# A gated delta-rule block: the scan with states as moving operands and block-diagonal stationaries placed by DMA

## What was changed

The operands are swapped in the scan: the state (`sp16`) and `u` (`uc`) are now the moving side as they are, and the keys, queries, P and inverse are the block-diagonal stationary side. These blocks (`kqb`, `tblk`, `kjb`, `pblk`, one buffer each, and `gk` of the gram product, two) are placed by DMA into buffers that were zeroed once. ScalarE issues the DMAs of `gk`, SyncE the others. The state is split with a parity mask, in two halves of two groups; the values are turned once for each chunk and their bias is a matmul; the output is turned (`dve_o_turn`) instead of the remainder. The first group's state product moves ahead of the gram product, and `pe_w2` waits for half of its input at a time.

```diff
-        def dve_key_blocks(dve, a, k, r, first=False):
...
-        def dve_s_blocks(dve, c, r):
...
+        def gram_blocks(eng, a, k, r):
+            if r == 0:
+                eng.wait_ge(kn_split, a + 1)
+            if r >= 2:
+                eng.wait_ge(*ra.on_filled(f"G{r - 2}{KT - 1}", a))
+            for q in range(Q4):
+                for hh in range(HH):
+                    hp = slice(q * C + hh * E, q * C + (hh + 1) * E)
+                    eng.dma_start(gk[hp, r % 2, hh, :, :, q, :].rearrange("p z u t -> p (z u) t"),
+                                 kq[hp, k, r, 0, :, :, :].rearrange("p z g (b t) -> p (z g b) t", t=C)
+                                 ).then_inc(gk_loaded[r % 2], 16)
+
+        def sp_kq_blocks(sp, c, k, r):
+            sp.wait_ge(u_filled, c * G4 + r)
+            for q, hp in quads():
+                sp.dma_start(kqb[hp, :, :, :, q, :].rearrange("p w z u t -> p (w z u) t"),
+                             kq[hp, k, r, :, :, :, :].rearrange("p w z g (b t) -> p (w z g b) t", t=C)
+                             ).then_inc(kqb_loaded, 16)
+
+        def sp_t_blocks(sp, c, r):
+            if r % RH == 0:
                 sp.wait_ge(tl_split, c * LQ + r // RH + 1)
                 sp.sem_inc(sp_passed, 1)
-                sp.wait_ge(u_filled, floor0(c * G4 + r - 1))
...
+            sp.wait_ge(u_filled, c * G4 + r)
+            for q, hp in quads():
+                sp.dma_start(tblk[hp, :, :, q, :].rearrange("p z u i -> p (z u) i"),
+                             tt[hp, :, r, :, :].rearrange("p z u i -> p (z u) i")).then_inc(tblk_loaded, 16)
+
+        def sp_pk_blocks(sp, c, k, r):
+            sp.wait_ge(kj_ready, c * G4 + r + 1)
+            sp.sem_inc(sp_passed, 1)
+            sp.wait_ge(so_done, c * G4 + r)
+            for q, hp in quads():
+                sp.dma_start(kjb[hp, :, :, q, :].rearrange("p z u t -> p (z u) t"),
+                             kj[hp, r % 2, :, :, :].rearrange("p z u t -> p (z u) t")).then_inc(kjb_loaded, 16)
+            sp.wait_ge(p_ready, c * G4 + r + 1)
+            for q, hp in quads():
+                sp.dma_start(pblk[hp, :, :, q, :].rearrange("p z u i -> p (z u) i"),
+                             pt[hp, k, r, :, :, :].rearrange("p z u i -> p (z u) i")).then_inc(pblk_loaded, 16)
...
+        def sp_chunk(sp, c, k, t=True, a=True, o=True, load=True):
+            sp_kq_blocks(sp, c, k, 0)
+            sp_pk_blocks(sp, c, k, 0)
+            if t:
+                sp_load_a(sp, c + 2)
+            if o:
+                sp_store(sp, c - 2, k)
+            if o:
+                sp_stored(sp, c - 2)
+            if load:
+                sp_load_d(sp, c, k)
+            sp_t_blocks(sp, c, 0)
+            for r in range(1, G4):
+                sp_kq_blocks(sp, c, k, r)
+                sp_t_blocks(sp, c, r)
+                sp_pk_blocks(sp, c, k, r)
...
+        def pe_ks(pe, c, r):
+
+            pe.wait_ge(kqb_loaded, (c * G4 + r + 1) * 16 * Q4)
+            pe.wait_ge(s_ready, c * 2 + r // 2 + 1)
+            pe.wait_ge(o_turned, floor0(c * G4 + r - 1))
+            for u in range(ku):
+                ins = mm3(xbank[r % 2][:, u * C:(u + 1) * C],
+                          lambda z: kqb[:, 0, z, u, :, :].rearrange("p q t -> p (q t)"),
+                          lambda z: sp16[:, z, r, u, :, :].rearrange("p h e -> p (h e)"), u == 0, u == ku - 1, True)
+            ins.then_inc(ks_done, 1)
...
+            for u in range(ku):
+                s = (ku + u) * C
+                ins = mm3(xbank[r % 2][:, s:s + C],
+                          lambda z: kqb[:, 1, z, u, :, :].rearrange("p q t -> p (q t)"),
+                          lambda z: sp16[:, z, r, u, :, :].rearrange("p h e -> p (h e)"), False, True, True)
             ins.then_inc(u_filled, 1)
...
+        def pe_s_and_o(pe, c, r):
+
+            pe.wait_ge(kjb_loaded, (c * G4 + r + 1) * 16 * Q4)
+            pe.wait_ge(u_ready, c * G4 + r + 1)
...
+            pe.wait_ge(pblk_loaded, (c * G4 + r + 1) * 16 * Q4)
...
             if a:
                 act_keys_high(act, c + 1, 1 - k)
                 act_beta(act, c + 1)
+                gram_blocks(act, c + 1, 1 - k, 0)
+                gram_blocks(act, c + 1, 1 - k, 1)
+            act_r(act, c, 0)
```

More of the change, by code:

```diff
@@ L163, in gated_delta_block @@
         tt = regI[:, 2 * part:3 * part].bitcast(F16).rearrange("p (r z l i) -> p z r l i", r=G4, z=2, i=C)
-        tblk = [sb("tblk0", [P, 2, UN, Q4, C], F16)[:, :, :, :, :],
-                regI[:, 3 * part:4 * part].bitcast(F16).rearrange("p (z u q i) -> p z u q i", z=2, q=Q4, i=C)]
+        tblk = sb("tblk", [P, 2, UN, Q4, C], F16)
+        pblk = regI[:, 3 * part:4 * part].bitcast(F16).rearrange("p (z u q i) -> p z u q i", z=2, q=Q4, i=C)
+        kqb = sb("kqb", [P, 2, 2, ku, Q4, C], F16)
+        kj = sb("kj", [P, 2, 2, ku, C], F16)
+        kjb = sb("kjb", [P, 2, ku, Q4, C], F16)
         bl = sb("bl", [P, LQ, C])
@@ L278, in last_lanes, with quads @@
             return capped(c + 2, CHUNKS)
-        def sp_t_blocks(sp, c):
-            for r in range(G4):
+        def quads():
+            return [(q, slice(q * C, (q + 1) * C)) for q in range(Q4)]
+        def gram_blocks(eng, a, k, r):
[9 more added lines that the diff above has]
+                                 ).then_inc(gk_loaded[r % 2], 16)
@@ L329, in pe_project @@
                 pe.wait_ge(*ra.on_free(n, a))
+                if w == "v":
+                    for z in range(2):
+                        nc.tensor.matmul(ra.bank(n)[:, :], bias_rows[:, z, 2, g * P:(g + 1) * P], ones_row[:, :],
+                                         start=z == 0, stop=False)
                 for t in range(KT):
                     ins = mm3(ra.bank(n)[:, :], lambda z: wqkv[:, z, wi, t, g * P:(g + 1) * P],
-                              lambda z: hf[:, z, t, :], t == 0, t == KT - 1)
+                              lambda z: hf[:, z, t, :], t == 0 and w != "v", t == KT - 1)
                 ins.then_inc(ra.filled(n), 1)
@@ L370, in pe_gram @@
                 for b in range(BG):
[L371 to L374, removed]
-                ins.then_inc(ra.filled(n), 1)
[L377 to L388, removed]
+                    for hh in range(HH):
+                        s = (b * HH + hh) * 2 * C
+                        ins = mm3(ra.bank(n)[:, s:s + 2 * C],
+                                  lambda z: gk[:, r % 2, hh, z, g * BG + b, :, :].rearrange("p q t -> p (q t)"),
+                                  lambda z: kq[:, k, r, :, z, g, b * C:(b + 1) * C], True)
+                ins.then_inc(ra.filled(n), 1)
+        def pe_ks(pe, c, r):
[7 more added lines that the diff above has]
+            ins.then_inc(ks_done, 1)
         def pe_u(pe, c, r):
-            pe.wait_ge(tb_loaded[r % 2], (c * RH + r // 2 + 1) * 16 * Q4)
+            pe.wait_ge(tblk_loaded, (c * G4 + r + 1) * 16 * Q4)
             pe.wait_ge(r_ready, c * G4 + r + 1)
-            pe.wait_ge(ublk_ready, c * G4 + r)
             for b in range(BG):
@@ L397, in pe_u @@
                     for hh in range(HH):
[L398 to L401, removed]
-            ins.then_inc(u_filled, 1)
[L404 to L422, removed]
@@ new lines, in pe_u @@
+            ins.then_inc(u_filled, 1)
+        def pe_s_and_o(pe, c, r):
+            pe.wait_ge(kjb_loaded, (c * G4 + r + 1) * 16 * Q4)
+            pe.wait_ge(u_ready, c * G4 + r + 1)
+            for u in range(ku):
+                s = (r % 2 * ku + u) * C
+                mm3(state[r // 2][:, s:s + C], lambda z: kjb[:, z, u, :, :].rearrange("p q t -> p (q t)"),
+                    lambda z: uc[:, r % 2, z, u, :], False, True, True)
+            pe.wait_ge(pblk_loaded, (c * G4 + r + 1) * 16 * Q4)
+            for u in range(ku):
+                for hh in range(HH):
+                    s = (ku + u) * C + hh * E
+                    ins = mm3(xbank[r % 2][:, s:s + E],
+                              lambda z: pblk[:, z, u * HH + hh, :, :].rearrange("p q t -> p (q t)"),
+                              lambda z: uc[:, r % 2, z, u, hh * E:(hh + 1) * E], False, True, True)
+            ins.then_inc(so_done, 1)
@@ L425, in add_row @@
         def add_row(out_, which):
-            nc.tensor.matmul(out_, ones_row[:, :], bias_rows[:, 0, which, :], start=True, stop=False)
-            nc.tensor.matmul(out_, ones_row[:, :], bias_rows[:, 1, which, :], start=False, stop=False)
+            nc.tensor.matmul(out_, ones_row[:, 0:P], bias_rows[:, 0, which, :], start=True, stop=False)
+            nc.tensor.matmul(out_, ones_row[:, 0:P], bias_rows[:, 1, which, :], start=False, stop=False)
         def pe_out_proj(pe, d, h):
@@ L506, in pe_chunk @@
                 pe_beta(pe, c + 1)
+            pe_ks(pe, c, 0)
             if d:
@@ L605, in act_norms @@
                 nc.scalar.activation(sdk[:, g, :], ra.bank(n)[:, 0:G4 * 8], ACT.Sqrt).then_inc(ra.act_read(n), 1)
-        def act_values(act, a, k):
-            for g in range(KT):
-                n = f"v{g}"
```

(135 more changed lines are left out.)

299 lines of the change are left out of this document (133 added, 166 removed).

## The computation

```python
def block(x):                               # x: 16 x 512 x 256
    h = rmsnorm(layernorm(x), ln1_scale)
    q, k, v = h @ wq + bq, h @ wk + bk, h @ wv + bv   # 16 heads of 16
    k = k / (norm(k) + 1e-6)
    beta = sigmoid(h @ wbeta + bbeta)
    for t in range(512):                    # S: 16 x 16 for each sequence and head
        S = S + beta[t] * outer(v[t] - S @ k[t], k[t])
        o[t] = S @ q[t]
    a = o @ wo + bo + layernorm(x)
    x = x + a + gelu(rmsnorm(a, ln2_scale) @ w1 + b1) @ w2 + b2
    y = layernorm(x)
    return x + y @ weight.T + y.reshape(..., 4, 64).sum(-2) @ disha
```

## Baseline

| what | value |
|---|---|
| time, median of 3 runs | 2112.35 us (2111.2 to 2115.43) |
| the profiled execution: time, span | 2112.32 us, 2110.6 us |
| busy: VectorE (DVE), TensorE (PE), GpSimd (POOL), ScalarE (ACT) | 1683.7, 1346.3, 1180.0, 740.6 us |
| L890 DVE `kqm<-kq,par_col`, x256 | 109.6 us |
| L896 DVE `kblk<-kq,quad_col`, x256 | 94.9 us |
| window 1018 to 1090 us: DVE, PE, POOL busy | 61.18, 41.22, 61.56 us |
| window 1090 to 1143 us: DVE, PE, POOL busy | 41.79, 41.34, 11.94 us |
| DMA packets; those under 512 bytes | 299654; 272162 |

### One profiled run, no edit

The page is one execution under the profiler, slowest core; times in us unless marked ns, Lnnn a source line. Parts: engine busy times, 40 slices in busy tenths (PEclk is TensorE's granted clock), DMA queues, the critical chain, the costliest instruction groups (busy, mean ns, idle before and its releaser), DMA issues.

```text
span 2110.6 us, 45115 instructions
## 1 busy us (share of the span) xinstructions
PE 1346.3 (64%) x17829; PEld 1013.7 (48%) x17829; DVE 1683.7 (80%) x2938; ACT 740.6 (35%) x1580; POOL 1180.0 (56%) x1211
## 2 busy tenths in 40 slices
PE   4423758576675846757575675757578574776586
PEld 2323545454554545545454554445455454545474
DVE  5698787889888888788888888788887888888552
ACT  3321513325252342515234261433525234251323
POOL 2669384572927558183764928367392755829300
PEclk8655768779696877868777796867868787787788
DMA  4001010201111020111101111020111102001020
GB/s 108 11 0 21 11 22 13 38 3 31 22 33 21 9 38 7 31 21 31 22 2 39 13 31 21 26 27 2 33 19 32 21 11 36 7 21 22 22 31 11
DMA packets 299654, 48.60 MB, mean 23 GB/s; under 512 B 272162, under 2 KB 299172, under 8 KB 299428
## 3 DMA queue, kind: packets, MB, share of 16 engines
q1 hardware_dynamic: 299428, 45.54, 12.0%
HBM read 20.34 MB, written 8.39 MB: 14 GB/s over the span
## 4 chain that ended last, share of the span: by engine, by line
DVE 33%; POOL 28%; issue 18%; PE 14%; ACT 4%; SPq 1%; DMA 1%; DVEq 0%; POOLq 0%; ACTq 0%
POOL regI L1208 12%; PE ps L272 12%; POOL prod L1204 12%; DVE ub L990 4%; DVE kjb L978 4%; DVE sblk L923 3%; DVE kblk L896 3%; DVE kk L942 3%; DVE kqm L890 3%; DVE regI L936 2%; POOL regI L1189 2%; DVE ptmp L906 1%; DVE kj L974 1%; DVE rr L967 1%; DMA tblk<-regI 1%
## 5 line engine op out<-in xcount | busy, mean ns | idle before, releaser
L1208 POOL TENSOR_TENSOR regI<-regI,prod 128x62 f32<-128x62 f32 (+15 forms) x496 | 461.9, 931 | 38.9
L1204 POOL TENSOR_TENSOR prod<-regI 128x62 f32<-128x62 f32 (+15 forms) x496 | 434.5, 876 | 38.9
L1163 POOL TENSOR_TENSOR pt<-ptmp,pt 128x512 f16<-128x512 f32 x60 | 77.3, 1288 | 468.1 <-ACT pt L646 468.1
L272 PE MATMUL ps<-w,gg 128*128 128x256 f16 x1536 | 275.5, 356 | 0.0
L272 PE MATMUL ps<-hd,w 128*128 128x256 f16 x1536 | 240.7, 325 | 5.0 <-DVE xd L1041 2.7
L990 DVE TENSOR_SCALAR ub<-uc,quad_col 128x512 f16<-128x512 f16 x256 | 222.1, 927 | 6.9
L272 PEld LDWEIGHTS ps<-w,gg 128*128 128x128 f16 x1536 | 184.4, 125 | 77.3 <-issue 21.7
L272 PEld LDWEIGHTS ps<-hd,w 128*128 128x128 f16 x1536 | 173.1, 117 | 51.0 <-DVE xd L1041 5.2
L978 DVE TENSOR_SCALAR kjb<-kj,quad_col 128x512 f16<-128x512 f16 x256 | 189.9, 802 | 2.3
L1170 POOL TENSOR_TENSOR gg<-ge,gg 128x512 f16<-128x512 f32 x64 | 82.9, 1296 | 194.5 <-ACT gg L717 194.5
L272 PE MATMUL ps<-kqm,kblk 128*128 128x128 f16 x1536 | 112.1, 237 | 121.7 <-DVE ptmp L906 85.4
(11 more groups left out here) (152 smaller groups left out, 2894.1 us busy)
## 6 DMA issues: line engine op xcount, KB each, us to landing
xa<-in_L_attn_x_dram SPq DMA_DIRECT2D x64, 128.0 KB, 2.8
xd<-in_L_attn_x_dram SPq DMA_DIRECT2D x64, 128.0 KB, 2.6
tblk<-regI SPq DMA_DIRECT2D x128, 64.0 KB, 2.4
regI<-regI SPq DMA_DIRECT2D x128, 64.0 KB, 2.4
out_dram<-xd SPq DMA_DIRECT2D x64, 128.0 KB, 2.3
regI<-in_L_attn_w_dram SPq DMA_DIRECT2D x2, 1024.0 KB
regI<-in_L_attn_wk_dram SPq DMA_DIRECT2D x1, 256.0 KB
regI<-in_L_attn_wq_dram SPq DMA_DIRECT2D x1, 256.0 KB
```

The source lines that it names most:

```text
L272: ins = nc.tensor.matmul(out_, lh(a), rh(b), start=first and n == 0, stop=last and n == 2, skip_group_check=skip)
L1163: nc.gpsimd.tensor_tensor(p_part(1, k, r), ptmp[:, :, :, :], p_part(0, k, r), ALU.subtract).then_inc(p_ready, 1)
L1204: g.tensor_tensor(tmp, al[:, j + 1:C, :, j:j + 1].to_broadcast(shape), tl[:, j:j + 1, :, 0:cols].to_broadcast(shape), ALU.mult).then_inc(p ...
L1208: last = g.tensor_tensor(dst, dst, tmp, ALU.subtract)
```

## Expected

VectorE would no longer set the period; scan (63 us less some overlap, groups paced by block DMAs) plus projections and gram product (about 47) make 109 us instead of 125.5, 16 less for 16 chunks: about 1860 us, range 1680 to 2050.

## Measured

Change in run time: +6.0%.

The changed kernel takes 2236.6 us (median of 4 runs, 2233.46 to 2246.14) beside 2111.77 us of the kernel before: ratio 1.0596, 95% interval 1.0561 to 1.063, so about 125 us slower. The profiled execution has a span of 2231.7 us.

A forecast was written before the change was run, and what follows sets the result against it.

The forecast's parts named there:

- the part with the projections: Rest of a chunk's period after the scan, projections and gram product beside the MLP: some 55 us would come to about 47.
- 8 us of masks: In the part with the projections: some 8 us of masks would go, while ScalarE's issues were added without a size.
- The second step that failed: Scan, lanes' turn to last group's matmuls: 69 us to 63 less some overlap (16 to first matmul, three 14s, 5 tail).
- the prediction had 61: VectorE's busy time a chunk would fall from 105 to about 61 us and set the period no more.
- 3 us for the transposes and the split state: Work coming back to VectorE for transposes of values and outputs and a split state, an estimated 3 us.
- 47 us of masks: Masked copies taken off VectorE, in the scan and the other part: 747 us in all or 47 us a chunk.
- the prediction's measure for a group: One group of the scan: 8 us of DMA, 4 of splitting, 2 of matmuls, 14 us.
- strongest way to slower: Scan's block sets queue one after another: group 24 us, period 139, about 2330 us; slower as a whole had chance 0.15.
- GpSimd's inverse stayed beside the scan: GpSimd's inverse, 68 us a chunk, lies beside the scan and should stay off the path.

## Afterwards

### Why the prediction was wrong

**The main cause of the slowdown: ScalarE stands still while it issues the gram product's block DMAs.** Each of its 32 issues a chunk holds it for 631 ns (median), 16 of them in a row for 12.14 us, at a point where VectorE's next step, and behind it the RMS norm, the masks of P and the next inverse, wait for ScalarE: VectorE stood 10.5 to 11.8 us there in each of 14 chunks, and 166.0 us of the run ScalarE's split of the remainder was held by issues. The part of a chunk behind the scan, from the last group's state update to the next lanes' turn of VectorE, grew from 56.0 to 63.9 us (means of 11 periods). With the same DMAs issued by SyncE alone that hold was gone, the part was 57.1 us and the kernel took 2126.7 us, ratio 1.002 to the kernel before instead of 1.0596: 5.8 of the 6.0 points (hundredths of the ratio) of the slowdown. With these blocks made by multiplies with column masks on VectorE it took 2088.6 us, ratio 0.9841, and that part was 53.6 us.

The Trainium skill, DMA: Bandwidth & Descriptors, section "Issuing engines are not separate DMA queues", says that issuing from several engines saves only the sequencer's time for starting a DMA, "which is usually small relative to the DMA itself". That the issuing engine pays this time agrees with the run in which SyncE issued these DMAs: 5.8 points went with it. That it is small does not hold here: 631 ns an issue against 2.1 us to landing (the median of these DMAs), and 12.14 us for 16 of them on an engine that others wait for.

**The step of the prediction that failed first** is the sum of the part with the projections: it took 8 us of masks off, named ScalarE's issues as an addition and gave them nothing: from 55 us to 47. That part measured 63.9 us, 17 more; the scan, below, missed by 8. The issues took about 20 us of ScalarE's time a chunk, of which some 7 lengthened the part (63.9 us against 57.1 with SyncE issuing). The trace of before had a price, 2.74 us for four issues of 64 KB on SyncE, and a row to show that bytes do not set it: four issues of 128 KB, the store of the output, took less.

```profile
1112.96 1.86 SPq L304 DMA_DIRECT2D out_dram<-xd  x4
```

Nor did the 8 us of masks come off where SyncE issued: TensorE's idle time ahead of the gram's matmuls was 121.7 us of the run before, 36.1 of it for the masks; with SyncE issuing it was 146.2 us, some 9 a chunk, 146.0 of it for the blocks' DMAs.

**The second step that failed** is that the scan would shrink from 69 to 63 us less some overlap once VectorE no longer set the period. VectorE's busy time did fall, to 66 us a chunk (the prediction had 61, with 3 us for the transposes and the split state, a term without a row; 47 us of masks went and 39 were saved, so some 8 came back). But the scan took 70.8 us on average. VectorE had been busy there without being the only bound. TensorE works about as long in both from the first group's matmul to the last state update: 36.9 us of 53 before, 36.7 of 52.3 with the gram blocks by VectorE; the MLP's matmuls lie between the groups in its list. What it waits for was exchanged. Before, over the run, the state updates waited 137.3 us for VectorE's blocks of u, and the state products 105.8 us for the output's low part and the state blocks. After, two groups of the changed kernel (busy, mean ns of one, idle before and its releaser) show:

```profile
L263 PE MATMUL ps<-w,gg 128*128 128x256 f16 x1536 | 236.3, 320 | 139.9 <-DVE gg L1071 139.0 <-POOL gg L1207 0.9
...
L263 PE MATMUL ps<-sp,kqb 128*128 128x32 f16 x3072 | 99.1, 181 | 40.6 <-DMA kqb<-kq 40.5
```

The 139.0 us are the MLP's product, placed ahead of the last group's matmul, waiting for the gelu's low part, which stands late in VectorE's list. Taking this wait away uncovered the next one each time: with the gram blocks by VectorE and the product moved behind the last group TensorE waited 91.0 us for u, with u moved forward as well 55.6 us for the blocks of P. Both moves and the gram blocks by VectorE together gave 2046.4 us (ratio 0.9679). There the scan lasted 59.0 us, under the 63 that the prediction had, but the rest of the period, which took over the product, 61.1. VectorE was then busy 1236.0 us, 448 less than before the change: that is how such a saving ends as a gain of 3%.

**Block DMAs in the scan** were the prediction's measure for a group (14 us, of which 8 for DMA) and its strongest way to slower, with queues that pile up to 2330 us. The steps from group to group came out at 12.6, 15.9 and 21.3 us in the changed kernel (means of 11 periods), so 14 was near for the first two, but by luck and hardly for DMA: with the gram blocks by VectorE they were 12.3, 15.4 and 21.7 us, and with 12 of the 16 issues of a group left out as well 12.0, 12.8 and 22.5, the kernel only 2.3 points faster. The third step was the MLP's product waiting for the gelu: with the product moved it was 11.2 us. The time forecast for that way, 2330 us, was not far from 2236.6, but slower was right as a possibility and wrong as a mechanism.

**What held:** the change takes VectorE off as the busiest engine (1059.3 us, behind TensorE and GpSimd), and GpSimd's inverse stayed beside the scan (after an inverse its list stood idle for 46 and 53 us in two chunks of the changed kernel). What stays open: which of the remaining waits, 14 to 16 us each chunk for the first group's inverse blocks above all, would give the rest; no run here moved that wait.

### What to carry to other kernels

Price a DMA twice: by its landing, and by the time its issue takes from the engine that issues it. In this kernel the second went by the number of issues, not by bytes (631 ns for 16 KB, 670 for 64 KB), and on a computing engine it stopped the list behind it; put issues on a queue that waits anyway, or make fewer of them. Before counting removed work of a busy engine as time, list for the engine that ends the stretch what it waits for next once that wait is gone: with fixed lists, one wait hides another.

### What was not expected of the hardware

The v projection fell to the lower clock. The same 12 matmuls of 512 columns took 2.75 us before and 2 x 2.74 us in the changed kernel. Before, 12 of the first 14 chunks had 2.75 us and two 5.28; in the changed kernel all had 2.94 to 5.48. TensorE's granted clock in that stretch, in the windows of before (first row) and of the changed kernel (second row): stretch, length, busy of PE, PEld, DVE, ACT and POOL, PEclk, DMA share, GB/s.

```profile
1096.50:1113.00 16.50, 15.94 (x98) 9.66 (x98) 10.54 (x21) 9.94 (x19) 0.00 (x0) 1.00 0.01 2
```
```profile
1148.30:1174.20 25.90, 24.39 (x127) 12.92 (x128) 12.57 (x24) 10.67 (x20) 0.00 (x0) 0.74 0.24 38
```

Two durations a factor of two apart fit the levels of 2.4 and 1.2 GHz. In the changed kernel TensorE had stood idle 2.68 us ahead of the projections and 1.30 us between them, for the normalised rows; before, 2.16 us ahead and not at all between. A kernel without any gram DMAs (2034.8 us) shows the 2 x 2.74 us too, so ScalarE's issues are not the reason; what moved the clock was not tested. Nor is this the slowdown: all the projections' matmuls took 146.1 us of the run before, 171.0 in the changed kernel and 182.2 with SyncE issuing, which was 5.8 points faster.

The price of an issue did not depend on who issues it either: 631 ns on ScalarE and 609 ns on SyncE (medians) for the same 16 KB.

VectorE's low part of the inverse, two subtractions of 128x1024 a chunk (fp16 from fp32), took 1212 ns each before and has a mean of 2372 ns after, its shape unchanged. The mean hides two cases: in every chunk but the last the first of a pair takes 3.65 to 3.92 us, the second 1.21 as before. The first now starts while GpSimd's 128x2048 multiply runs; in VectorE's and GpSimd's timelines of the changed kernel:

```profile
1078.19 4.79 DVE L999 TENSOR_TENSOR regI<-kk,regI 128x1024 f16<-128x1024 f32 x2 [1.25 <-ACT regI L718]
```
```profile
1077.02 3.75 POOL L1226 TENSOR_TENSOR regI<-regI,bl 128x2048 f32<-128x2048 f32 x1 [0.64 <-DVE regI L983]
```

The first of the two takes 3.65 us of the 4.79 and ends 1.08 us after the multiply, about the time that one takes otherwise, as if it had stood still until then; that is read from the times alone. Before, another subtraction of VectorE lay beside the same multiply, that of the remainder's low part (L967, 1025.02 us), and took 2.83 us; with GpSimd idle the changed kernel shows 0.43 us for it. No run moved either of them apart.
